# Decoder layer: TensorE's late transposes put ahead of the scores, GpSimd's bias adds behind the sinks add

**Profile.** The page is one execution under the profiler, slowest core; times in us unless marked ns, Lnnn a source line. Parts: engine busy times, 40 slices in busy tenths (PEclk is TensorE's granted clock), DMA queues, the critical chain, the costliest instruction groups (busy, mean ns, idle before and its releaser), DMA issues. The chain is left out here.

```text
span 2101.9 us, 47022 instructions
## 1 busy us (share of the span) xinstructions
PE 1971.7 (94%) x15488; PEld 1609.6 (77%) x15488; DVE 1612.6 (77%) x5784; ACT 933.2 (44%) x3481; POOL 772.0 (37%) x879
## 2 busy tenths in 40 slices
PE   5799999999999989899999999999995999999699
PEld 4688888888888867778888888888874777677587
DVE  4788777777787777777777777777772899999787
ACT  3444555555455544445545555555551222222233
POOL 2244434333333323323233232333311455555354
PEclk8999999999999999999999999999997999999899
DMA  5136311112111221111111111211005433233354
GB/s 192 53 84 150 80 52 62 52 51 72 52 62 61 82 91 52 61 41 52 52 51 55 58 51 54 85 56 52 32 31 192 137 87 87 88 87 87 126 213 160
DMA packets 73966, 170.37 MB, mean 81 GB/s; under 512 B 6928, under 2 KB 15632, under 8 KB 73632
## 3 DMA queue, kind: packets, MB, share of 16 engines
q1 hardware_dynamic: 64160, 146.80, 21.1%
q0 software_dynamic: 3840, 8.39, 2.2%
q10 hardware_dynamic: 5760, 12.59, 1.6%
HBM read 109.03 MB, written 50.41 MB: 76 GB/s over the span
## 5 line engine op out<-in xcount | busy, mean ns | idle before, releaser
L637 ACT ACTIVATE pr<-pr,mx 128x128 f32<-128x128 f32 x1024 | 399.0, 391 | 450.4 <-DVE mx L838 450.4
L708 POOL TENSOR_TENSOR m<-m,rope_sb 128x512 f32<-128x512 f32 x160 | 208.1, 1301 | 525.4 <-ACT m L624 525.4
L505 PE MATMUL wP<-xTh,wh 128*128 128x256 f32 x1280 | 377.7, 295 | 6.0 <-DVE xTl L798 3.5
L505 PE MATMUL wP<-xTl,wh 128*128 128x256 f32 x1280 | 363.5, 284 | 0.0
L505 PE MATMUL wP<-xTh,wl 128*128 128x256 f32 x1280 | 362.5, 283 | 0.0
L1086 PE MATMUL y<-kv,tap 128*128 128x288 f32 x1280 | 330.6, 415 | 26.9 <-DVE res L1134 9.8
L1086 PEld LDWEIGHTS y<-kv,tap 128*128 128x128 f32 x1280 | 241.0, 192 | 116.5 <-issue 23.8
L505 PEld LDWEIGHTS wP<-xTh,wh 128*128 128x128 f32 x1280 | 245.6, 192 | 9.2 <-issue 4.3
L505 PEld LDWEIGHTS wP<-xTl,wh 128*128 128x128 f32 x1280 | 245.9, 192 | 0.0
L855 DVE TENSOR_SCALAR pr<-pr,rden 128x128 f32<-128x128 f32 x1024 | 238.5, 296 | 9.1
L505 PEld LDWEIGHTS wP<-xTh,wl 128*128 128x128 f32 x1280 | 245.3, 192 | 0.0
(11 more groups left out here) (108 smaller groups left out, 3789.4 us busy)
## 6 DMA issues: line engine op xcount, KB each, us to landing
tap<-padded_taps SPq DMA_DIRECT2D x64, 256.0 KB, 3.3
kk<-in_ctxt SPq DMA_DIRECT2D x64, 192.0 KB, 3.1
x_in<-in_x SPq DMA_DIRECT2D x16, 512.0 KB, 3.9
xt_split<-xTh SPq DMA_DIRECT2D x16, 512.0 KB, 2.6
xt_split<-xTl SPq DMA_DIRECT2D x16, 512.0 KB, 3.6
xb<-in_x SPq DMA_DIRECT2D x16, 512.0 KB, 4.5
fsum<-in_factors POOLq DMA_DIRECT2D x8, 1024.0 KB, 8.8
x_part_rows<-x SPq DMA_DIRECT2D x16, 512.0 KB, 3.1
```

The source lines that it names most:

```text
L505: last = pe.matmul(wP[:, h * T:(h + 1) * T], w[:, n, c, h * P:(h + 1) * P], a[:, s, c, :], start=(c == 0 and i == 0), stop=(c == KD - 1 an ...
L637: act.activation(pr[:, s, a, cols], pr[:, s, a, cols], ACT.Exp, bias=mx[:, s, i:i + 1], scale=-1.0, accum_out=ac[:, s, i:i + 1])
L708: pool.tensor_tensor(m2[:, s], m2[:, s], rope_sb[:, 1 if i == 0 else 0, 1:3], ALU.mult).then_inc(sin_ready, 1)
```

**Starting point.**

| what | value |
|---|---|
| time, median of 3 runs | 2108.79 us (2103.72 to 2109.15) |
| profiled execution, its own time | 2103.72 us |
| span of the profiled execution | 2101.9 us, granted clock 0.979 |
| TensorE matmul busy | 1971.7 us (94%) |
| VectorE busy | 1612.6 us (77%) |
| ScalarE busy | 933.2 us (44%) |
| GpSimd busy | 772.0 us (37%) |

**Task.**

```python
x = x + attn(layernorm(x))                       # 32 heads of 64, 8 KV heads, rope, window 128, sinks
x = x + ssm_conv(ctx, ctx, layernorm(x))         # per-head causal convolution over 512
x = x + mixed_ffn(layernorm(x))                  # sum of 8 factors of 512 x 512

# attn, in short
qkv = x @ qkv_w.T + qkv_b
q, k = rope(q), rope(k)
logits = where(mask, -inf, q @ k.T * scale)      # causal, 128 wide
m = max(logits); e = exp(logits - m)
w = e / (sum(e) + exp(sinks - m))
out = (w @ v) @ out_w.T + out_b
```

**Patch.** Three engines' orders within a slot are changed; no instruction is added or removed. On TensorE and ScalarE the transposes of x1 and their evacuation from wP move to where the first sweep has those of x: ahead of the scores on TensorE, ahead of the evacuation of the product with v (`o_high`) on ScalarE. On GpSimd the two bias adds on xb move behind the sinks add of their slot (and the small powers).

```diff
@@ TensorE
                         if x_next(y, p, j):
                             x_transposes(y.window(p) + 1, p % 4 - 1)
+                        elif x1_here(y, p, j):
+                            x1_transposes(y.window(p) - 3, p % 4 - 1,
+                                          (QM + 1) * 2 * B if y.drain else (QM + 1) * y.window(p) + 1 + p % 4)
                         if j == 0 and y.here(p, 2):
                             scores(y, p)
                         u, jj = (p - 4, 1) if j == 0 else (p - 3, 0)
                         if y.here(u, 0):
                             pv(y, u, jj)
-                        if x1_here(y, p, j):
-                            x1_transposes(y.window(p) - 3, p % 4 - 1,
-                                          (QM + 1) * 2 * B if y.drain else (QM + 1) * y.window(p) + 1 + p % 4)
@@ ScalarE
                         if x_next(y, p, j):
                             x_high(y.window(p) + 1, (p // 4 + 1) % 2, p % 4 - 1, y.m + p // 4)
+                        elif x1_here(y, p, j):
+                            x1_evac(y.window(p) - 3, p % 4 - 1)
                         u, jj = (p - 4, 1) if j == 0 else (p - 3, 0)
                         if y.here(u, 0):
                             o_high(y, u, jj)
-                        if x1_here(y, p, j):
-                            x1_evac(y.window(p) - 3, p % 4 - 1)
@@ GpSimd
                             rotate(y, p, rope_index(n))
-                        if p % 4 == 1 and j == 0 and not y.first and not late(y, 2, p):
-
-                            pool.wait_ge(xb_landed, 16 * (y.window(p) - 1))
-                            for t in range(NT):
-                                last = pool.tensor_tensor(xb[:, t, :], xb[:, t, :], bo_sb[:], ALU.add)
-                            last.then_inc(xb_ready, 1)
                         if y.here(p, 2):
...
                             sinks_shifted(y, p, j)
...
+                        if p % 4 == 1 and j == 0 and not y.first and not late(y, 2, p):
+
+                            pool.wait_ge(xb_landed, 16 * (y.window(p) - 1))
+                            for t in range(NT):
+                                last = pool.tensor_tensor(xb[:, t, :], xb[:, t, :], bo_sb[:], ALU.add)
+                            last.then_inc(xb_ready, 1)
```

**Estimate beforehand.** The prediction took TensorE to bound the attention stage, so only changes in its waits count. It summed 2108.8 + 6 (second sweep) + 10 (first sweep) to 2125 us, range 2111 to 2138 us.

**Effect.** Run time went up by 1.4%.

| | before | after |
|---|---|---|
| median | 2108.31 us (4 runs, 2103.72 to 2109.15) | 2134.15 us (4 runs, 2130.77 to 2138.66) |
| ratio | | 1.0135, 95% interval 1.0119 to 1.0149 |
| span of the profiled execution, clock | 2101.9 us, 0.979 | 2131.4 us, 0.979 |
| TensorE matmul busy | 1971.7 us (94%) | 1981.7 us (93%) |
| one window, first sweep | 46.72 us | 48.44 us |

A forecast was written before the change was run, and what follows sets the result against it.

The forecast's parts named there:

- the residual add becomes late: First sweep, VectorE: the residual add waits for the moved bias adds (2.5 us), leaving VectorE and its masks 0.75 us late.
- the term for GpSimd's part: First sweep, about 14 windows: VectorE 0.75 us late in each, about 10 us lost on TensorE.
- the first slot loses, the second wins: Second sweep, transposes ahead of the scores: first slot loses net 0.85 us waiting for normalised rows, second wins 0.4 us.
- The forecast of 6 us for this part: Second sweep, transposes moved in both slots: net 0.45 us lost a window, about 13 windows, about 6 us.
- strongest way to a faster kernel: Both sweeps: transposes win in both slots and bias adds cost nothing, giving 2098 us; chance of over 0.3% faster 0.07.
- the rows would arrive in time once TensorE slips: Second sweep: normalised rows are ready for the moved transposes, so both slots win 0.4 us, 11 us in all.
- the bias adds would vanish in slack: First sweep: the moved GpSimd bias adds are absorbed in slack, instead of costing about 10 us.

**Why the direction was right and the size short.**

The main cause of the 26 us is GpSimd's part of the change: with the two bias adds moved alone the kernel took 2128.86 us against 2106.81 us, 22 us more, and 1.73 us in each steady first-sweep window. The transposes moved alone cost 7 us.

**Right: the residual add becomes late.** The prediction had the bias adds (2.5 us) start behind the sinks add and end only when VectorE already wants their result, which after VectorE's idle time of 0.88 us and its earlier masks left VectorE 0.75 us late in a window. With the collision described below taken out, by holding GpSimd's rope multiplication back, a window was still 0.70 us longer than before (47.41 against 46.71 us).

**Wrong: the term for GpSimd's part, 10 us where 22 us were measured.** The prediction saw that the four scalings took 1.65 us beside the bias adds instead of 0.87 us, and counted it as a cost that the move takes away. The step that failed is that it then costed the scalings behind the late residual add at their undisturbed time. Before the change they ended 0.28 us ahead of the rope multiplication of the same slot (652.48 and 652.76 us), less than the delay; in the profile after, the last of the four began at 572.5 us, 0.1 us into a multiplication of 1.33 us, and took 1317 ns instead of 279. In the steady windows the collision was not removed but moved from a slot with slack (the transposes there began at 648.39 us, the slow scalings ended at 647.01 us) to one with none, where the transposes of the probabilities then wait 0.71 us and the scores 0.59 us. Keeping the multiplication behind the scalings brought 2128.86 us down to 2113.27 us, 1.04 us a window; the same added wait in the kernel before changed nothing (ratio 0.9995). TensorE's wait of 0.71 us went with it, and 0.58 us of the other stayed. So a window's 1.73 us are 1.04 us of collision and 0.70 us of lateness. The Trainium skill's "SBUF — State Buffer", section "SBUF: two separate sides", says that VectorE (in a two-port mode, or with two SBUF inputs against a GpSimd operation that reads SBUF) and GpSimd take a shared port pair as "an exclusive lock, not a bandwidth split", for the whole instruction, whichever starts first. Here the trace agrees: one scaling is stretched to the end of GpSimd's instruction, and its three neighbours keep 279 to 286 ns. The order of the starts as recorded does not bear it out everywhere: in the first window of the kernel before, a scaling recorded from 127.71 us, ahead of the bias adds at 128.00 us, took 2939 ns, to the end of both of them; GpSimd was issuing a transfer up to 127.98 us.

**Right: the first slot loses, the second wins.** In the second sweep the transposes ahead of the scores were predicted to wait for the rows that VectorE normalises just then, net 0.85 us lost, and to fill a wait of the scores in the other slot, 0.4 us won. With only the second slot moved the kernel took 2102.31 us against 2106.81 us, 0.43 us less a window; with both moved 0.50 us more, so by the difference the first slot costs 0.93 us. TensorE's wait for the rows is 1.36 us in the profile after. The forecast of 6 us for this part met 7.3 us.

**The other side.** The prediction's strongest way to a faster kernel had two conditions. The first, that the rows would arrive in time once TensorE slips, did not come true. VectorE starts the normalisation 3.7 us after TensorE starts the product with v of the slot before, in the kernel before (1183.01 and 1186.67 us) as in the kernel after (1207.44 and 1211.11 us). The rows slip along with TensorE, and the wait comes back, 14 times between 960 and 1600 us. The second, that the bias adds would vanish in slack, holds in one variant: with a signal for each bias add the residual add waits 1.23 us instead of 2.48 us, and the time is 2102.69 us. The residual add then comes 1.25 us earlier, more than the 0.70 us by which VectorE was late, so the lateness goes, and with it the collision that it ran into.

**What to carry to other kernels.**

When a change makes an engine later by a fraction of a microsecond, lay its next operations against what the other engines do at that new time, above all VectorE's SBUF-to-SBUF operations against GpSimd's: a collision seen at the old place can come back at the new one, and it costs the rest of the other's instruction, or of two that stand back to back, not a share. Put a removed collision to credit only where the engine it delayed was being waited for: at the old place that was so in the first two windows, and not in the steady ones. An operation put into an idle gap ahead of a critical one only fills the gap if its own input is ready when the gap begins; the same move can win in one slot and lose twice that in the next, so cost each slot. A consumer that needs one of two results should have a signal for the first.

**What the runs showed of the hardware.**

- A VectorE scaling of 128x128 float32 in SBUF that takes 271 to 288 ns alone took 1317 ns when a GpSimd multiplication had started 0.1 us before it, 1062 ns beside a bias add in the kernel before, and 2939 ns beside two bias adds back to back in the first window of that kernel. In the profile this stands as busy time of VectorE, not as a wait: only the longest duration of the line gives it away.
- The small sum for the denominators, with two SBUF inputs (128x4), took 640 ns instead of 160 ns when it met the second bias add, and 2.85 us when it met both, while the residual add, which reads PSUM and SBUF, kept its 0.69 us beside the same bias add. The Trainium skill's "SBUF — State Buffer", section "SBUF: two separate sides", has the two-input case for a GpSimd operation that reads SBUF, and the 640 ns agree.
- An added wait made a kernel 15.6 us faster, by keeping one 1.3 us GpSimd instruction off one 0.28 us VectorE instruction in each window.
